# Autocorrelation stage: norm statistics and the softmax scaling on ScalarE, the lag products between the two weight transforms; the last MLP pair's up products stored first

## The diff under test

In the MLP the last pair runs only 23 counting steps ahead, as the other pairs do. Its up products are stored in `first_up`; the other 9 steps and the keeping of the larger half stand between the additions of its up steps, then VectorE multiplies, and the first 8 groups of transposes come after the up products instead of between them.

In the autocorrelation the weights' even part is multiplied with the K spectrum of the next-batch transform that is already there (`kf`, now two slots), so the V-even transform and its eviction go. The order of TensorE and VectorE changes as shown. The row sum and the sum of squares are two accumulating ScalarE passes with GpSimd arithmetic between and behind them; the multiplication by the inverse sums is 8 ScalarE instructions. Some entries of the Fourier matrices change with this.

```diff
 # sparse_mlp, VectorE, last pair
-                    elif left:
+                    else:
...
-                        late = iter([*range(done + 1, COUNTS), *apply])
+                        late = iter([*range(done + 1 if left else done, COUNTS), *apply])
...
                         for q in range(STEPS):
-                            gate_step(j + 1, 1 - half, q, next_late)
+                            if left:
+                                gate_step(j + 1, 1 - half, q, next_late)
+                            else:
+                                whole_up_step(j, q, next_late)
...
+                    if first or not left:
+                        for q in range(STEPS):
+                            for p in range(2):
+                                n = slice(2 * q * WIDE, 2 * (q + 1) * WIDE)
+                                part = s[:, 2 * half + p, n]
+                                nc.vector.tensor_tensor(part, part, first_up[:, p, n], ALU.mult)
+                            v.drain().then_inc(h_ready, 4)
...
 # autocorrelation, GpSimd
                     for p in range(2):
+                        st = norm.st[:, p, :]
+                        pool.wait_ge(sum_ready[p], it)
+                        nc.gpsimd.tensor_tensor(st[:, 1:2], st[:, 0:1], share[:, 0:1], ALU.mult).then_inc(mean_ready[p], 1)
+                        pool.wait_ge(square_ready[p], it)
+                        nc.gpsimd.tensor_tensor(st[:, 2:3], st[:, 2:3], share[:, 1:2], ALU.mult)
+                        pool.drain()
+                        pool.tensor_scalar(st[:, 14:15], st[:, 2:3], EPS, None, ALU.add)
+                        pool.drain()
+                        norm_power(nc, st, norm.nhalf[:, :])
+                        pool.drain()
+                        pool.tensor_scalar(shift[:, p:p + 1], st[:, 1:2], st[:, 15:16], None, ALU.mult
+                                           ).then_inc(shift_ready[p], 1)
...
 # VectorE
                     nc.vector.tensor_reduce(wsum[:, :], left[:, p, :, :], AX.X, ALU.add)
                     v.drain()
-                    nc.vector.reciprocal(wsum[:, :], wsum[:, :])
-                    v.drain()
-                    nc.vector.tensor_tensor(left[:, p, :, :], left[:, p, :, :],
-                                            wsum[:, :].unsqueeze(2).to_broadcast([P, DC, LAGS]), ALU.mult
-                                            ).then_inc(w_ready, 1)
+                    nc.vector.reciprocal(wsum[:, :], wsum[:, :]).then_inc(inverse_ready, 1)
...
                 def step(b, it, p, last):
                     top_first(b, p)
-                    if p == 1:
-                        add(b - 1, it, 0, last)
-                    elif not is_first(b):
-                        add(b - 1, it - 1, 1, False)
                     top_rest(b, p)
                     if not (last and p == 1):
-                        product(b + 1, it, p, last)
-                    if not last:
-                        v.wait_ge(norm.ready[p], it + 1)
-                        norm.stats_one(v, it + 1, p)
-                    weighted(b, it, p, last)
+                        product(b + 1, 1 - p, it, p, last)
+                    if not is_first(b):
+                        v.wait_ge(wprod_read, b)
+                    weighted(b, 0, kf[:, p, :, :], it, p, last)
+                    if p == 1:
+                        add(b - 1, it, 0, last)
+                    elif not is_first(b):
+                        add(b - 1, it - 1, 1, False)
+                    v.wait_ge(vf_crossed, 32 * (b + 1))
+                    weighted(b, 1, vf[:, :, :], it, p, last)
+                    v.drain().then_inc(wprod_ready, 1)
...
 # ScalarE
+                def statistics(it, p):
+                    st = norm.st[:, p, :]
+                    act.wait_ge(norm.landed[p].full, norm.landed[p].turn(it))
+                    nc.scalar.activation(squares[:, :], norm.xn[:, p, :], ACT.Identity, accum_out=st[:, 0:1])
+                    act.drain().then_inc(sum_ready[p], 1)
+                    act.wait_ge(mean_ready[p], it)
+                    nc.scalar.activation(squares[:, :], norm.xn[:, p, :], ACT.Square, bias=st[:, 1:2], accum_out=st[:, 2:3])
+                    act.drain().then_inc(square_ready[p], 1)
+
+                def weights(b, p):
+                    act.wait_ge(inverse_ready, b + 1)
+                    for c in range(DC):
+                        nc.scalar.activation(left[:, p, c, :], left[:, p, c, :], ACT.Copy, scale=wsum[:, c:c + 1]
+                                             ).then_inc(w_ready, 1)
...
-                    for i in range(2):
-                        evacuate(at(f"v{i}", it, p, last), vf[:, 2 * i, :])
-                        act.drain().then_inc(vf_ready[i], 1)
+                    evacuate(at("v", it, p, last), vf[:, 0, :])
+                    act.drain().then_inc(vf_ready, 1)
                     if not is_first(b):
                         act.wait_ge(wT_read, b)
+                    if not last:
+                        statistics(it + 1, p)
+                        normalised(it + 1, p)
+                    weights(b, p)
                     evacuate(at("wT", it, p, last), wT[:, :])
                     act.drain().then_inc(wT_ready, 1)
-                    if not last:
-                        normalised(it + 1, p)
...
 # TensorE
                         for c in range(4 * j, 4 * j + 4):
+                            pe.wait_ge(w_ready, DC * b + (c + 1))
                             done = nc.tensor.transpose(PS[:, bank, (c % 4) * P:(c % 4 + 1) * P], left[:, p, c, :], ident[:, :])
...
                     pe.wait_ge(wT_ready, b + 1)
-                    for i in range(2):
-                        transform(at(f"w{i}", it, p, last), [WE + i], [wT[:, :]])
-                    pe.drain().then_inc(wT_read, 1)
+                    transform(at("w0", it, p, last), [WE], [wT[:, :]])
                     if more:
                         lags(b + 1, it, p, last)
+                    transform(at("w1", it, p, last), [WO], [wT[:, :]])
+                    pe.drain().then_inc(wT_read, 1)
                     pe.wait_ge(wprod_ready, b + 1)
```

More of the change, by code:

```diff
@@ L2064, in body @@
                 def body(j, half, left):
-                    if not is_first(j):
+                    if left and not is_first(j):
                         for q in range(STEPS):
@@ L2241, in body @@
                     first, second = is_first(j), isinstance(j, int) and j == 1
-                    done = 0 if first else COUNTS_BEHIND_FIRST if second else COUNTS_EARLY if left else COUNTS
+                    done = 0 if first else COUNTS_BEHIND_FIRST if second else COUNTS_EARLY
                     counts = iter(range(done, COUNTS))
@@ L2254, in body @@
                         for q in range(STEPS):
-                            first_up_step(q, lambda at: some(1))
+                            whole_up_step(0, q, lambda at: some(1))
                     elif second:
@@ L2271, in next_late @@
                                     todo()
-                        some(1)
+                        if left:
+                            some(1)
                         v.wait_ge(y_added, 4 * j)
+                        if not left:
+                            v.wait_ge(down_read, READS * j)
                         for q in range(STEPS):
-                            gate_step(j + 1, 1 - half, q, next_late)
+                            if left:
+                                gate_step(j + 1, 1 - half, q, next_late)
+                            else:
+                                whole_up_step(j, q, next_late)
                         for _ in range(COUNTS):
@@ L2284, in body @@
                             keep(half, p)
[L2285 to L2290, removed]
+                    if first or not left:
[5 more added lines that the diff above has]
+                            v.drain().then_inc(h_ready, 4)
+                    counts = iter(range(COUNTS_BEHIND_FIRST if first else COUNTS_EARLY if left else 0))
                     def some_next(n):
@@ L2297, in body @@
                         begin(j + 1, 1 - half)
-                    if not first:
+                    if left and not first:
                         for q in range(STEPS):
                             weighed(j, q)
[L2301 to L2309, removed]
+                            up_step(j, q, lambda at: some_next(1))
                     some_next(1)
@@ L2347, in down_p1, with up_p1 @@
                     nc.scalar.activation(y1, PS[:, DOWN_BANK[D1], :], ACT.Copy).then_inc(y_first, 1)
-                def up_p1(j, q):
-                    if q >= 2 and not is_first(j):
+                def up_p1(j, q, weighed):
+                    if q >= 2 and weighed:
                         act.wait_ge(h_ready, 4 * STEPS * j + 4 * (q - 1))
@@ L2405, in body @@
                             silu(j + 1, 1 - half, q)
-                    if first:
+                    if first or not left:
```

(134 more changed lines are left out.)

33 lines of the change are left out of this document (14 added, 19 removed).

## What the kernel has to compute

```python
# block 4: x is (16, 128, 1024), I = 2752
s = silu(x @ w_gate.T)
s = where(|s| is among the smaller half of its row, 0, s)
s = s * (x @ w_up.T)
y = s @ w_down.T
# block 5: Q = layernorm(x), K = V = ctx, all (16, 128, 1024); along the 128 positions
corr = ifft(fft(Q) * conj(fft(K))).real
w, idx = top_k(corr, 9);  w = softmax(w)
out[pos] = sum_i w[i] * V[min(idx[i] + pos, 127)]
```

## The kernel as it stood

| | us |
|---|---|
| time before, median of 3 runs | 4413.86 (4408.6 to 4423.16) |
| profiled execution | 4406.19 |
| its span | 4404.4 |
| TensorE busy | 4056.5 (92%) |
| VectorE busy | 2880.4 (65%) |
| ScalarE busy | 1806.2 (41%) |
| GpSimd busy | 813.1 (18%) |
| 3500 to 3529 us, last MLP pair: TensorE busy | 0.89 of 29 |
| 3860 to 3900 us, autocorrelation: TensorE, VectorE, ScalarE, GpSimd busy | 35.97, 34.44, 14.94, 1.63 of 40 |

### Profiler output for the unedited kernel

How to read it: one execution, slowest core, us unless ns; L and a number is a source line. 1 busy time by engine, 2 the same in 40 slices (tenths; PEclk the granted TensorE clock), 3 DMA queues, 4 the chain that set the end, 5 groups by cost and what they waited for, 6 DMA issues and landing times. The chain is left out here.

```text
span 4404.4 us, 61337 instructions
## 1 busy us (share of the span) xinstructions
PE 4056.5 (92%) x19554; PEld 2324.7 (53%) x19554; DVE 2880.4 (65%) x6332; ACT 1806.2 (41%) x3555; POOL 813.1 (18%) x633
## 2 busy tenths in 40 slices
PE   8999999799997999899689999999999797899899
PEld 4455554566664555466355556565656353444454
DVE  4555454666665544348888888888898824888432
ACT  3343333355553111036665555556565602333100
POOL 0000000211112455510102130202121121100344
PEclk9999999899998999999789999999999898999999
DMA  3001010232223243488477989898989686444221
GB/s 143 29 29 43 29 35 28 103 109 99 101 96 136 106 160 160 194 296 273 164 272 239 325 286 327 273 321 291 315 292 303 240 276 210 134 140 143 88 96 67
DMA packets 206200, 767.61 MB, mean 174 GB/s; under 512 B 22785, under 2 KB 40578, under 8 KB 203906
## 3 DMA queue, kind: packets, MB, share of 16 engines
q1 hardware_dynamic: 205954, 764.45, 50.7%
HBM read 654.79 MB, written 84.41 MB: 168 GB/s over the span
## 5 line engine op out<-in xcount | busy, mean ns | idle before, releaser
L2464 PE MATMUL g_ps<-g_ring,g_xT 128*128 128x344 f32 x3584 | 1065.5, 459 | 91.1 <-ACT g_u L2353 38.0
L2464 PEld LDWEIGHTS g_ps<-g_ring,g_xT 128*128 128x128 f32 x3584 | 687.2, 193 | 460.8 <-ACT g_u L2353 39.1
L2543 PE MATMUL g_ps<-g_ring,g_sT 128*128 128x512 f32 (+1 forms) x1232 | 533.7, 593 | 3.5 <-ACTq L2379 1.9
L2365 ACT ACTIVATE g_spare_act<-g_high,g_small 128x1504 bf16<-128x1504 uint16 x256 | 394.5, 1542 | 310.5 <-DVE g_small L2123 186.4
L2365 ACT ACTIVATE g_spare_act<-g_low,g_small 128x1504 bf16<-128x1504 uint16 x256 | 394.4, 1543 | 167.9 <-DVE g_small L2123 154.0
L2543 PEld LDWEIGHTS g_ps<-g_ring,g_sT 128*128 128x128 f32 (+1 forms) x1232 | 232.2, 190 | 292.7 <-issue 290.5
L2096 DVE TENSOR_SCALAR_CACHE_REDUCE g_spare<-g_low,g_small 128x1248 uint16<-128x1248 uint16 x256 | 376.5, 1508 | 8.5 <-issue 4.8
L2096 DVE TENSOR_SCALAR_CACHE_REDUCE g_spare<-g_high,g_small 128x1248 uint16<-128x1248 uint16 x256 | 376.3, 1507 | 2.0 <-issue 0.5
L624 PE MATMUL a_ps<-a_wqkv,a_xT 128*128 128x512 f32 x768 | 337.8, 593 | 0.0
L560 ACT ACTIVATE a_probs<-a_ps,a_nmax 128x128 f32<-128x128 f32 x512 | 181.3, 366 | 215.4 <-DVE a_nmax L469 207.3
L2155 DVE TENSOR_TENSOR g_u<-g_u,g_ps 128x344 f32<-128x344 f32 x276 | 138.4, 510 | 161.9 <-PE g_ps L2464 131.8
(11 more groups left out here) (298 smaller groups left out, 6024.9 us busy)
## 6 DMA issues: line engine op xcount, KB each, us to landing
g_ring<-w_sums SPq DMA_DIRECT2D x256, 688.0 KB, 5.0
g_ring<-in_w_gu SPq DMA_DIRECT2D x192, 688.0 KB, 5.2
g_ring<-w_down_sums SPq DMA_DIRECT2D x160, 512.0 KB, 4.6
g_ring<-in_w_down SPq DMA_DIRECT2D x120, 512.0 KB, 4.5
x<-k_xr SPq DMA_DIRECT2D x80, 512.0 KB, 2.9
k_xn<-x SPq DMA_DIRECT2D x80, 512.0 KB, 5.5
k_xr<-x SPq DMA_DIRECT2D x64, 512.0 KB, 6.1
m_blocks<-in_w_gu SPq DMA_DIRECT2D x16, 1376.0 KB, 9.3
```

The lines of the kernel that those rows point to most:

```text
L2365: nc.scalar.activation(spare_act[:, p, :], keys[:, p, DVE_COLS:I], ACT.Sign, scale=-1.0, bias=trial[:, p:p + 1], accum_out=signs[:, p:p + 1])
L2464: last = nc.tensor.matmul(PS[:, bank, 0:WIDE], xT[:, half, a, c, :], ring[:, slot, c * WIDE:(c + 1) * WIDE], start=(c == 0), stop=(c == HC ...
L2543: last = nc.tensor.matmul(PS[:, DOWN_BANK[k], :], sT[0:q, DOWN_PRODUCTS[k][0], c + h, :], ring[0:q, slot, h * BANK:(h + 1) * BANK], start= ...
```

## Forecast, written ahead of the run

TensorE was taken to set the autocorrelation's pace, VectorE just behind. 11.2 us per batch makes 146 us for 13 batches, plus 9 us for three others, less the MLP's 23: 4414 + 155 - 23 = 4546 us, range 4500 to 4590.

## Measured

The edit cost 2.9% of the run time.

The changed kernel takes 4534.61 us (median of 4 runs, 4527.6 to 4536.86) against 4411.23 us for the kernel before in the same session: ratio 1.0288, 95% interval 1.0267 to 1.0308. It is slower by 123 us.

What follows compares the result with a forecast made beforehand.

Steps and rivals of the forecast that it cites:

- 11.2, for 13 batches: Autocorrelation: each batch grows by 8.8 + 2.0 + 2.3 - 1.85 = 11.2 us, for 13 batches 146 us.
- 9 us for the other three: Autocorrelation: the first batch and the last two, said to have no statistics, together add 9 us.
- ScalarE's segment, from the eviction of V to that of the transposed weights, grows by 8.8 us: Autocorrelation, ScalarE: 6.7 us of statistics and norm plus 2.4 us of scalings, only some 0.3 us idle before.
- The multiplication in front of the inverse stands bare, about 2 us: Autocorrelation: lag products move ahead of the second weight transform, so VectorE's multiplication, about 2 us, is exposed before the inverse.
- The lower clock costs 2.3 us: Autocorrelation, after the long pause: first weight transform 3.7 instead of 1.85 us, part of the lag products longer, 2.3 us.
- V gives 1.85 us: Autocorrelation, TensorE: half of the 3.70 us V transforms goes, saving 1.85 us per batch.
- The statistics do not hide: Autocorrelation: ScalarE's statistics stay exposed; if hidden behind the inverse or next spectra, about 4391 us; chance of faster 0.07.
- The MLP gains 23 us: MLP's last pair: the 29.80 us pause goes, about 12 us stay between up products and down; net gain 23 us.

## Afterwards

### Why the prediction held, and where its terms were off

The main cause of the loss is the place of the norm statistics on ScalarE. They stand between the eviction of the V spectra and the scaling of the weights, and TensorE, which runs in order, waits there for the scaled weights in every batch. From the end of V to the first weight transform TensorE took 10.33 us (3860.53 to 3870.86) against 2.26 us before (3864.55 to 3866.81). With the scalings and the eviction behind them put ahead of the statistics, and no work taken away, the kernel took 4426.4 us instead of 4534.6: 108 us of a loss that is about 150 us in the autocorrelation and, with the MLP's gain, 123 us in the kernel. The mechanism was the one that was forecast; that the sum also came so close is in part luck, as the terms show.

A step of the autocorrelation, inverse to inverse over the steady part of the stage, took 25.8 us before (3743.53 to 4053.42 us, 12 steps) and 36.8 us after (3735.77 to 4140.82 us, 11 steps), 11.0 us more. The prediction had 11.2, for 13 batches, and 9 us for the other three; the stage lasted 151.4 us longer where that makes 155. (14 batches have statistics, all but the last two.) Term by term:

- *ScalarE's segment, from the eviction of V to that of the transposed weights, grows by 8.8 us.* On TensorE, which waits for it, it grew by 8.07 us (10.33 - 2.26). The statistics and the norm were put at 6.7 us and took 5.9: the accumulating passes, put at 1.45 us each, took 1.06 and 1.15 us with 0.19 for the read of the accumulator, and GpSimd's small operations 0.19 to 0.57 us each. The eight scalings took 2.43 us together, 0.3 us each, as forecast from the exponentials. The Trainium skill, in "ScalarE: Activation LUTs", section "Rules for kernel authors", budgets about 0.3 us per ACTIVATE with a pointer operand as bias and about 0.83 ns per element; for the 128 elements of a scaling, whose pointer operand is the scale, that makes an estimate of 0.41 us. The trace agrees within 0.02 us: one scaling took 0.39 us, and they follow at 0.30 us because they overlap.
- *The multiplication in front of the inverse stands bare, about 2 us.* TensorE waits 1.91 us there, against 0.26 us before. With only the lag products put back behind both weight transforms the wait went and the kernel took 4503.7 us, 31 us less. That is 2.7 us per batch (36.8 to 34.2 us by the same count) and not 1.65, because the longer lag products and inverses go with it.
- *The lower clock costs 2.3 us.* For what it counted this was near: the first weight transform took 3.78 instead of 1.98 us and the lag products 4.56 us on average instead of 3.81, 2.55 us together. What it put at nothing is the inverse, which took 8.82 instead of 7.13 us in 6 of 11 steps, 0.9 us on average. By subtraction, 11.0 less 8.07 and 1.65 (1.91 - 0.26), with the 1.72 us of V given back, 3.0 us are left for the clock; the rows make some 0.4 us more, since the 12 steps before hold one of 29.2 us. With filler matmuls in the pause the first weight transform took 1.98 us and the lag products 3.73, the step 33.9 us, 2.9 less, and the kernel 4500.9 us. The slow inverses stayed in that run, and they were gone in the one with the lag products behind both transforms: they go with the short wait ahead of the inverse, not with the long pause. Why they come in some batches only, no run shows.
- *V gives 1.85 us.* It gave 1.72 (3.70 to 1.98).
- *The statistics do not hide.* A faster kernel, about 4391 us, was forecast for the case that ScalarE reaches them while TensorE is still at the inverse or the next spectra. In this order it cannot: it must first empty V, which TensorE computes last ahead of the transposes, and it stands waiting for that bank (2.35 us of idle time ahead of the eviction).
- *The MLP gains 23 us.* The stage ended 22.4 us earlier, and its part alone on the kernel before gained 25 us (4382.4 against 4407.9). But the two figures that were named for it, a pause of 29.80 us that goes and 12 us that stay, make 17.8 us and not 23. Both sides were larger: the gap between up and down is 15.8 us, and from the first up product to the first down product the kernel before needed 39 us beyond the 65 of the products.

Per batch the sum was too high by 0.7 and 0.35 us in its first two terms and too low by at least 0.7 us in the third, so that 11.2 against 11.0 owes something to errors of both signs. The total missed by 11 us (4546 against 4534.6): the forecast was 132 us more, the spans differ by 129 us and the medians by 123, and it started from 4414 us where the kernel before has a median of 4411.

The granted clock shows the third term directly. The windows of the kernel after over one pause, and then over the inverse of the same batch, which started at 3918.63 us (length, busy of PE, PEld, DVE, ACT, POOL, then the granted clock, DMA share, GB/s):

```profile
3896.00:3900.00 4.00, 0.00 (x0) 0.00 (x0) 2.48 (x4) 2.90 (x5) 0.52 (x3) 0.81 0.60 138
3900.00:3904.00 4.00, 1.11 (x4) 0.73 (x4) 0.00 (x0) 2.69 (x7) 0.95 (x3) 0.50 0.75 255
3904.00:3908.00 4.00, 3.20 (x7) 1.56 (x7) 0.00 (x0) 1.96 (x6) 0.00 (x0) 0.50 0.00 0
3908.00:3912.00 4.00, 4.00 (x14) 2.90 (x13) 3.27 (x6) 0.00 (x0) 0.00 (x0) 0.50 0.00 0
3912.00:3916.00 4.00, 3.89 (x26) 3.12 (x26) 0.53 (x2) 1.19 (x2) 0.00 (x0) 0.99 0.61 186
...
3920.00:3922.00 2.00, 2.00 (x4) 0.76 (x3) 1.92 (x15) 1.38 (x5) 0.00 (x0) 0.50 0.00 0
```

The clock falls to 0.50 (1.2 instead of 2.4 GHz) within the pause and is still there while the first weight transform and the first lag products run; the wait is paid first and the slow matmuls behind it. The Trainium skill says of this, in "TensorE: Matmul & The Clock Gate", section "What's actually happening": "the default state is throttled, and activity releases the throttle." The filler agrees with it: with useless matmuls in the pause the granted clock was 1.00 in the windows over it (3886 to 3894 us of that run), and the first weight transform took 1.98 us.

The 90% of TensorE's busy time hides all this, since slow matmuls count as busy, and so do transposes that follow the scalings one by one (39.9 us in the autocorrelation, against 18.1 before): 4092.5 us after, 36 more than before, with 16 transforms of V less to do. The Trainium skill, in "Perfetto Trace Analysis", section "Identifying the Most-Contended Engine", warns that matmul busy time is no good measure of how near the limit a kernel is, since pipelined matmuls look smaller in a trace. These two profiles agree with the warning, by another route: here the busy time grew while the work shrank.

With the scalings ahead of the statistics and the lag products behind both transforms the kernel took 4409.6 us, still 27 us more than with the MLP's part alone (4382.4). The rows of the whole stage say where they lie: against the kernel with the MLP's part alone TensorE spends 23 us more on weight transforms, which run at the lower clock in part (6.46 us in one batch and 3.70 in another), 20 us more on transposes paced by the scalings (2.3 to 2.5 us instead of 1.06 to 1.09) and 15 us more on the waits ahead of these, and saves 27.5 us on the spectra of K and V, some 30 us in sum. What stays open is how much of this would go if the scalings alone went back to VectorE; no run did that.

### What to carry to other kernels

When work moves to an idle engine, ask at which point of that engine's own order it lands: 41% busy says nothing if the new work stands between an eviction and the result that the busiest engine waits for. Put what the next matmul needs first and work for later batches behind it. And add to each long pause of TensorE what the matmuls behind it cost at the lower clock, here 2.6 us on a wait that grew by 8.

### What the runs showed that was not expected

- The clock also fell where TensorE had paused only briefly. With a pause of 1.26 us ahead of the transposes, eight transposes spread over 2.52 us behind it and 0.80 us of waiting after them, the granted clock was 0.50 from 3876 to 3880 us in the kernel with the scalings first, in some batches and not in others:

```profile
3872.00:3876.00 4.00, 2.52 (x8) 1.15 (x8) 2.48 (x4) 3.75 (x11) 0.00 (x0) 0.90 0.56 134
3876.00:3880.00 4.00, 3.54 (x4) 1.51 (x5) 1.29 (x2) 2.68 (x5) 0.65 (x4) 0.50 0.72 259
```

- The inverse took 8.82 instead of 7.13 us in about half of the steady batches of the changed kernel, behind a wait of only 1.91 us and a second weight transform at full speed; its clock was 0.50 from 3920 to 3922 us. With the lag products behind both transforms, which removes the wait, the steady batches had none.
- Extra matmuls made the kernel faster: 34 us for 14 batches with 8 of 512 columns and 4 of 128 columns each.
